# Key logits in two PSUM banks and one slot ahead, the keys' bias on ScalarE, two passes on GpSimd

## The chip, the cores and the metric

The kernel runs on one core of a Trainium2 chip. The metric is the device time of one execution in microseconds (us), as the median of several runs; lower is better. PE is TensorE, DVE is VectorE, ACT is ScalarE, POOL is GpSimd, and SP is the engine that issues most DMAs.

## What is computed

A post-norm decoder layer on 16 sequences of 64 tokens, 512 wide: a dequantized self attention, a cross attention and a ternary feed-forward network, each followed by the residual and a layer norm. The change touches only the cross attention:

```
qh = einsum('bcn,oc->bon', q, Wq)          # 8 heads of 64
kh = einsum('bcn,oc->bon', k, Wk)
qh = softmax(qh, axis=-2) * SCALE          # over the 64 of a head
kh = softmax(kh, axis=-1)                  # over the 512 of a row
context = einsum('bhdn,bhen->bhde', kh, vh)
out = einsum('bhde,bhdn->bhen', context, qh) ... Wo, + bo
norm = maximum(sqrt(sum(out * out, axis=1)), 1e-12)
x = layernorm(x + out / norm * g * sqrt(64))
```

## The kernel before

`decoder_layer` runs four blocks one after the other: `prepare_block`, `attention_block`, `cross_block` (the one that is changed) and `ffn_block`. In the profiled run `cross_block` computes from about 637 to 904 us.

`cross_block` goes through 8 tiles (`i`) of 8 slots each (`s` = 0 to 7, numbered on as `n = 8 i + s`). A tile is two batches of 512 columns, a slot is one block of 128 rows of one batch, so `n` also names an item. Every engine has its own function `slot(i, s, n)`, and `schedule` calls it for tiles 0 to 9 (two tiles more than there is data for, to drain). Each engine runs its queue strictly in the order in which `slot` writes it; engines are tied by counting semaphores, `wait_ge(name, count)`, and `reached` is the same wait, left out where the count is zero or less. The middle tiles 2 to 6 are a hardware loop (`Fori`), the others are written out.

An item passes through the engines so:

- PE in slot n: key logits `kl` (L970), query logits `ql` (L976), the context product `gm` of item n-2 (L999), the transposes `trk` of the keys of item n-1 (L1009) and `trp` of the queries of item n-3 (L1016). In slots 2 and 6 also `nb` with `u` (L1028), in slot 3 the attention product `ob` (L959), in slot 5 the sums of squares (L1040), in slot 0 the spread of the norms (L1048).
- DVE in slot n: `k_neg`, the negated row maximum (L1063); `q_rcp` of item n-2 (L1067), which waits until POOL has normalized item n-3, since there is one `q_rcp`; `k_bias` = `k_neg` times a scale (L1071); `q_max` (L1075), the subtraction into `p_q` (L1078), `q_sum` of item n-1 (L1087). In slots 2 and 6 also `m_sb` (L1098), in slot 5 `ss` (L1106), in slot 7 `rn_wide` (L1110, each norm copied 64 times) and the last pass of the layer norm into `x2_rows` (L1128), in slot 1 `y1` (L1115), in slots 4 and 5 the statistics.
- ACT in slot n: `p_t` of item n-4 out of PSUM (L1157), `e_k` = exp of the keys with `k_bias` (L1165, with a read of the accumulator behind it), in slots 1 and 5 `g_t` (L1171), `e_t` of item n-1 (L1177), exp of the queries in `p_q` (L1182). In slot 0 the halves `cs` and `xs` of the next batch (L1145, L1148), in slot 4 `o_sb` and `sq` out of `ob` (L1190, L1191), in slot 5 the scaling of `c_raw` (L1138), in slot 6 again `cs` and `xs`, for the next tile.
- POOL in slot n: `p_q` of item n-2 times `q_rcp` (L1225); in slots 1 and 6 the low halves `cs` and `xs` (L1213, L1217); in slot 2 the residual `z` (L1235); in slot 5 the powers `rn` (L1238) and `rstd` (L1242).

`kl` has one PSUM bank, so key logits n wait for exp n-1 (`k_exped`); `ql` has two, so query logits n wait for the subtraction of item n-2 (`q_shifted`).

Of the kernel before, what the change touches and what calls it, by code (L numbers as in the profile page):

```python
# [17 lines left out]
ALU = mybir.AluOpType  # L18
# [5 lines left out]
P = 128  # L24
# [805 lines left out]
def cross_block(nc, ins, keep, x1_dram, q_dram):  # L830
# [9 lines left out]
    with ExitStack() as ctx:  # L840
# [37 lines left out]
        kl = ps("kl", [P, D], F32)  # L878
        ql = ps("ql", [P, 2, D], F32)
# [17 lines left out]
        def schedule(eng, slot):  # L897

            def tile(i, slots):
                for s in range(slots):  # L900
                    slot(i, s, i * SLOTS + s)

            tile(0, SLOTS)
            tile(1, SLOTS)
            with eng.Fori(2, TILES - 1) as i:
                tile(i, SLOTS)
            tile(TILES - 1, SLOTS)
            tile(TILES, SLOTS)
            tile(TILES + 1, SLOTS)

        @block.sync
        def _(sp):
# [32 lines left out]
            tile(0, True, False)  # L945
            with sp.Fori(1, TILES - 1) as i:
                tile(i, False, False)
            tile(TILES - 1, False, True)
# [5 lines left out]
        def _(pe):  # L954
            def attend():

                for c in range(NT):
                    for b in range(2):
                        last = nc.tensor.matmul(ob[b * XD:(b + 1) * XD, :], m_sb[:, b, c, :], p_t[:, b, c, :],  # L959
                                                start=(c == 0), stop=(c == NT - 1))  # L960
                return last

            def slot(i, s, n):
                b, t = s // NT, s % NT
                seq = 2 * i + b
                if live(n, 0, ALL):
                    pe.wait_ge(m["c_split"], 2 * i + b + 1)
                    reached(pe, m["k_exped"], n)
                    for part, w in enumerate((wqk_hi, wqk_lo)):
                        last = nc.tensor.matmul(kl[:], w[:, 1, t * P:(t + 1) * P], cs[:, b, :],  # L970
                                                start=(part == 0), stop=(part == 1))
                    last.then_inc(m["k_logits"], 1)
                    pe.wait_ge(m["x_split"], 2 * i + b + 1)
                    reached(pe, m["q_shifted"], n - 1)
                    for part, w in enumerate((wqk_hi, wqk_lo)):
                        last = nc.tensor.matmul(ql[:, s % 2, :], xs[:, b, t * P:(t + 1) * P], w[:, 0, :],  # L976
                                                start=(part == 0), stop=(part == 1))
                    last.then_inc(m["q_logits"], 1)
# [72 lines left out]

            schedule(pe, slot)

        @block.vector
        def _(dve):
            nc.vector.memset(half8[:], -0.5).then_inc(m["half8_set"], 1)

            def slot(i, s, n):
                b, t = s // NT, s % NT
                if live(n, 0, ALL):  # L1060
                    dve.wait_ge(m["k_logits"], n + 1)
                    reached(dve, m["k_biased"], n)
                    nc.vector.tensor_reduce(k_neg[:], kl[:], AX.X, ALU.max, negate=True).then_inc(m["k_maxed"], 1)  # L1063
# [4 lines left out]
                if live(n, 0, ALL):  # L1068
                    dve.wait_ge(m["k_maxed"], n + 1)
                    reached(dve, m["k_exped"], n)  # L1070
                    nc.vector.tensor_scalar(k_bias[:], k_neg[:], k_scale, None, ALU.mult).then_inc(m["k_biased"], 1)  # L1071
                    dve.wait_ge(m["q_logits"], n + 1)
                    q3 = ql[:, s % 2, :].rearrange("p (h d) -> p h d", h=XH)
# [33 lines left out]
                if s == 7 and live(n, SLOTS, ALL):  # L1107
                    dve.wait_ge(m["rn_raw"], i)
                    reached(dve, m["rb_done"], i - 1)
                    nc.vector.tensor_copy(rn_wide[:].rearrange("p j (b o) -> p (j b) o", b=2),  # L1110
                                          rn[:, :, None].to_broadcast([P, SLOTS, XD])).then_inc(m["rn_done"], 1)
# [22 lines left out]
        def _(act):  # L1134
# [15 lines left out]
            def slot(i, s, n):  # L1150
# [9 lines left out]
                if live(n, 0, ALL):  # L1160
                    act.wait_ge(m["k_biased"], n + 1)
# [3 lines left out]
                    nc.scalar.activation(e_k[:, s % 2, :], kl[:], ACT.Exp, bias=k_bias[:], scale=k_scale,  # L1165
# [20 lines left out]
                if s == 4 and live(n, SLOTS, ALL):  # L1186
# [17 lines left out]
        def _(pool):  # L1204
# [16 lines left out]
            def slot(i, s, n):  # L1221
# [7 lines left out]
                if s == 6 and live(n, 0, ALL - SLOTS):  # L1229
                    split(i + 1, 0, n - 1)  # L1230
# [5 lines left out]
                if s == 5 and live(n, SLOTS, ALL):  # L1236
                    pool.wait_ge(m["ss_copied"], i)
                    nc.gpsimd.tensor_tensor(rn[:], ss[:], half8[:], ALU.pow).then_inc(m["rn_raw"], 1)  # L1238
                if s == 5 and live(n, 2 * SLOTS, ALL):
# [3 lines left out]
                                            ).then_inc(m["rstd_done"], 1)  # L1243

# [306 lines left out]
```

## Time and profile before

| | before |
|---|---|
| median of 3 runs | 1083.22 us (1082.75 to 1083.29) |
| the profiled execution | 1084.66 us |
| its span | 1082.9 us |
| busy over the span: PE, DVE, ACT, POOL | 958.1, 814.9, 497.8, 369.8 us |
| `kl` (L970), first to last start | 639.7 to 878.2 us |
| one tile of the loop, 788.45 to 819.50 | 31.05 us |

How to read it. "busy" is the time in which an engine computes; several engines work beside each other, so the sums overlap. The view that groups instructions by line gives count, busy time and mean of one, then how long the engine sat idle just before such an instruction, and what released it (`<-`). The view in order of time gives start, duration, engine, line, and in brackets the idle time before the instruction, where it is worth showing. Start times are from the start of the span. The start of one instruction to the start of the next on the same engine can be up to some 0.15 us shorter than the duration, as their ends overlap.

### The profile page before, as it was taken

Reading aid. Unit: us, or ns where it says so; the run is one execution under the profiler, and the core shown is the slowest. Engines: PE = TensorE matmul, PEld = TensorE weight load, DVE = VectorE, ACT = ScalarE, POOL = GpSimd, SP = SyncE. Lnnn points to the kernel's source line nnn. Section 1 sums busy time; section 2 is a strip of 40 time slices with the busy share of each in tenths; the row PEclk is TensorE's granted clock in tenths of the full one; section 3 lists DMA queues with packets and bytes.
Section 4 is the critical chain, followed back from the end, with each engine's and each line's share of the span. In section 5 each row is a group of like instructions: output and inputs, shape, how many; then the busy total and the mean of one; then the engine's idle time right before and its main releaser. Section 6 shows DMA issues by size and latency. Waiting matters only on the chain. (4 is left out here: it accounts for less than half of the span.)

```text
span 1082.9 us, 24456 instructions
## 1 busy us (share of the span) xinstructions
PE 958.1 (88%) x9131; PEld 624.0 (58%) x9131; DVE 814.9 (75%) x1489; ACT 497.8 (46%) x1332; POOL 369.8 (34%) x355
## 2 busy tenths in 40 slices
PE   2269999998999799999999859999989886999997
PEld 0257666776666577777776525555555554444443
DVE  6478888688888799999999739888888964434434
ACT  2146655433333333343433339778777852420330
POOL 1178888222222222222222225455445531000000
PEclk9989999999999899999999879999999997999999
DMA  9930000133334233232222212122222000001001
GB/s 356 415 148 2 2 2 21 38 102 118 99 99 127 69 100 102 75 105 91 92 82 82 92 51 75 38 69 68 68 68 63 30 31 1 1 1 39 1 1 39
DMA packets 42661, 82.87 MB, mean 77 GB/s; under 512 B 5600, under 2 KB 14176, under 8 KB 42432
## 3 DMA queue, kind: packets, MB, share of 16 engines
q1 hardware_dynamic: 41072, 80.48, 22.1%
q8 instruction: 66, 1.08, 0.4%
q10 hardware_dynamic: 1488, 1.02, 0.4%
q14 instruction: 35, 0.29, 0.1%
HBM read 70.99 MB, written 10.49 MB: 75 GB/s over the span
## 5 line engine op out<-in xcount | busy, mean ns | idle before, releaser
L471 PE MATMUL pj<-keep_xt_hi,keep_weights 128*128 128x128 f16 x2560 | 235.7, 221 | 19.2 <-DVE by_sin L656 15.9
L471 PE MATMUL pj<-keep_xt_lo,keep_weights 128*128 128x128 f16 x1280 | 225.8, 221 | 0.0
L471 PEld LDWEIGHTS pj<-keep_xt_hi,keep_weights 128*128 128x128 f16 x2560 | 198.6, 99 | 45.5 <-DVE by_sin L656 24.1
L763 ACT ACTIVATE probs<-probs,neg_max 128x64 f32<-128x64 f32 x256 | 85.9, 336 | 233.4 <-DVE neg_max L671 233.4
L808 POOL TENSOR_TENSOR rot<-by_cos,by_sin 128x640 f32<-128x640 f32 x64 | 98.8, 1543 | 231.2 <-DVE by_sin L656 231.2
L545 PE MATMUL oacc<-keep_weights,c_hi 128*128 128x512 f16 x512 | 155.4, 386 | 2.5 <-DVE c_lo L688 2.5
L471 PEld LDWEIGHTS pj<-keep_xt_lo,keep_weights 128*128 128x128 f16 x1280 | 126.6, 99 | 0.0
L656 DVE TENSOR_TENSOR by_sin<-pj,keep_sin 64x640 f32<-64x640 f32 x128 | 105.2, 822 | 1.7
L1225 POOL TENSOR_TENSOR p_q<-p_q,q_rcp 128x512 f32<-128x512 f32 x64 | 66.8, 1044 | 98.0 <-DVE q_rcp L1067 96.2
L545 PE MATMUL oacc<-keep_weights,c_lo 128*128 128x512 f16 x256 | 98.7, 385 | 0.0
L545 PEld LDWEIGHTS oacc<-keep_weights,c_hi 128*128 128x128 f16 x512 | 47.1, 99 | 51.4 <-DVE c_lo L688 3.1
L1165 ACT ACTIVATE e_k<-kl,k_bias,keep_xfac 128x512 f32<-128x512 f32 x64 | 50.2, 784 | 33.1 <-DVE k_bias L1071 32.9
L1063 DVE TENSOR_REDUCE k_neg<-kl 128x1 f32<-128x512 f32 x64 | 43.9, 686 | 27.0 <-PE kl L970 26.2
L817 POOL TENSOR_TENSOR probs<-probs,rcp 128x256 f32<-128x256 f32 x64 | 39.3, 614 | 66.2 <-DVE rcp L681 66.2
L1439 POOL TENSOR_TENSOR frstd<-fveps,keep_neg_half 128x1 f32<-128x1 f32 x8 | 4.5, 557 | 164.2 <-DVE fveps L1393 164.2
L688 DVE TENSOR_TENSOR c_lo<-pv,c_hi 128x512 f16<-128x512 f32 x64 | 44.2, 691 | 19.2 <-ACT c_hi L772 19.1
L653 DVE TENSOR_TENSOR by_cos<-pj,keep_cos 128x640 f32<-128x640 f32 x64 | 52.3, 817 | 8.2 <-PE pj L471 7.3
L698 DVE TENSOR_TENSOR qk_lo<-rot,qk_hi 128x640 f16<-128x640 f32 x64 | 57.9, 905 | 0.0
L798 POOL TENSOR_TENSOR keep_weights<-ffn_in,keep_weights 128x512 f16<-128x512 f32 (+1 forms) x42 | 44.6, 1068 | 34.1 <-ACT keep_weights L739 28.4
L1376 DVE SCALAR_TENSOR_TENSOR h<-up_ps,keep_up_s,silu 128x512 f32<-128x512 f32 x32 | 24.0, 750 | 38.9 <-PE up_ps L1316 34.3
L478 PE MATMUL pj<-keep_weights,keep_xt_hi 128*128 128x128 f16 x512 | 52.5, 226 | 0.0
L558 PE MATMUL pv<-probs_t,v_rows 64*128 64x256 f32 x256 | 45.5, 431 | 5.5 <-DVE probs L664 3.6
(218 smaller groups left out, 2342.9 us busy)
## 6 DMA issues: line engine op xcount, KB each, us to landing
ffn_in<-in_ffn_w SPq DMA_DIRECT2D x96, 256.0 KB, 3.0
keep_weights<-in_w_int SPq DMA_DIRECT2D x32, 640.0 KB, 18.7
ternary_scratch<-q_out SPq DMA_DIRECT2D x48, 128.0 KB, 1.8
keep_ffn_q<-ternary_scratch SPq DMA_DIRECT2D x24, 256.0 KB, 4.0
keep_weights<-in_x_rows SPq DMA_DIRECT2D x1, 2048.0 KB, 11.2
x_res<-in_x_rows SPq DMA_DIRECT2D x8, 256.0 KB, 2.7
x_scratch<-keep_x_out SPq DMA_DIRECT2D x8, 256.0 KB, 2.1
ffn_in<-in_c_rows SPq DMA_DIRECT2D x8, 256.0 KB, 2.7
```

What stands on the lines that cost most here:

```text
L471: last = nc.tensor.matmul(pj[:, at:at + HD], w[:, g, k, at:at + HD], xs[:, k * P:(k + 1) * P], start=(k == 0 and part == 0), stop=(k == KT ...
L478: last = nc.tensor.matmul(pj[:, QK:PC], xs[:, k * P:(k + 1) * P], w[:, g, k, QK:PC], start=(k == 0 and part == 0), stop=(k == KT - 1 and p ...
L545: last = nc.tensor.matmul(oacc[:, t % 2, :], cs[:, m % 2, cols], w[:, g, h, PC:WC], start=(g == 0 and h == 0 and part == 0), stop=(g == GR ...
L558: last = nc.tensor.matmul(pv[:, b, 0:HS], v_rows[rows, m % NV, :], probs_t[rows, :], start=True, stop=True)
L653: nc.vector.tensor_tensor(by_cos[:].rearrange("p (h t) -> p h t", h=heads), src, cos[:, None, :].to_broadcast([P, heads, P]), ALU.mult)
L656: last = nc.vector.tensor_tensor(out[a:a + HALF], src[b:b + HALF], sin[b:b + HALF, None, :].to_broadcast([HALF, heads, P]), ALU.mult)
L698: nc.vector.tensor_tensor(qk_lo[:], rot[:], qk_hi[:], ALU.subtract).then_inc(qk_split, 1)
L763: last = nc.scalar.activation(probs[:, cols], probs[:, cols], ACT.Exp, bias=neg_max[:, h:h + 1], accum_out=psum_row[:, h:h + 1])
L798: nc.gpsimd.tensor_tensor(weights[:, g, k, 1, a:b], ring[j % RING][:, 0:b - a], weights[:, g, k, 0, a:b], ALU.subtract).then_inc(lo_done, 1)
L808: nc.gpsimd.tensor_tensor(rot[:].rearrange("p (b h q) -> p h b q", b=2, h=GH + 1), by_cos[:].rearrange("p (h b q) -> p h b q", h=GH + 1, b=2),
L1165: nc.scalar.activation(e_k[:, s % 2, :], kl[:], ACT.Exp, bias=k_bias[:], scale=k_scale, accum_out=z_k[:, b, t:t + 1]).then_inc(m["k_exped" ...
L1225: nc.gpsimd.tensor_tensor(p3, p3, q_rcp[:, :, None].to_broadcast([P, XH, XD]), ALU.mult).then_inc(m["q_normed"], 1)
```

## The change

- `kl` gets two banks and `ql` one. A new helper `key_logits(n)` issues the key logits; PE issues those of item n+1 at the head of slot n, those of item 0 ahead of everything. Key logits n now wait for exp n-2. Query logits n wait for the subtraction of item n-1.
- `k_bias` moves from DVE to ACT, as an ACTIVATE of one column per row right ahead of `e_k`; `e_k` waits for it. `k_neg` n+1 on DVE now waits for `k_bias` n on ACT.
- On ACT the scaling of `c_raw` moves from slot 5 to slot 4 (behind `sq`), the halves of the next tile from slot 6 to slot 5.
- On POOL the low halves of the next tile move from slot 6 to slot 5, behind that slot's `p_q` and ahead of `rn` and `rstd`. `rn_wide` (slot 6) and the last pass of the layer norm (slot 7) move from DVE to POOL.
- The hardware loops over the middle tiles of `cross_block` are written out.

```
-        kl = ps("kl", [P, D], F32)
-        ql = ps("ql", [P, 2, D], F32)
+        kl = ps("kl", [P, 2, D], F32)
+        ql = ps("ql", [P, D], F32)
...
-            tile(0, SLOTS)
-            tile(1, SLOTS)
-            with eng.Fori(2, TILES - 1) as i:
+            for i in range(TILES + 2):
                 tile(i, SLOTS)
-            tile(TILES - 1, SLOTS)
-            tile(TILES, SLOTS)
-            tile(TILES + 1, SLOTS)
...
+            def key_logits(n):
+                seq, t, b = n // NT, n % NT, n // NT % 2
+                pe.wait_ge(m["c_split"], seq + 1)
+                reached(pe, m["k_exped"], n - 1)
+                for part, w in enumerate((wqk_hi, wqk_lo)):
+                    last = nc.tensor.matmul(kl[:, n % 2, :], w[:, 1, t * P:(t + 1) * P], cs[:, b, :],
+                                            start=(part == 0), stop=(part == 1))
+                last.then_inc(m["k_logits"], 1)
...
+                if live(n, 0, ALL - 1):
+                    key_logits(n + 1)
                 if live(n, 0, ALL):
-                    pe.wait_ge(m["c_split"], 2 * i + b + 1)
-                    reached(pe, m["k_exped"], n)
+                    pe.wait_ge(m["x_split"], 2 * i + b + 1)
+                    reached(pe, m["q_shifted"], n)
...
-                    dve.wait_ge(m["k_maxed"], n + 1)
-                    reached(dve, m["k_exped"], n)
-                    nc.vector.tensor_scalar(k_bias[:], k_neg[:], k_scale, None, ALU.mult).then_inc(m["k_biased"], 1)
...
-                if s == 7 and live(n, SLOTS, ALL):
-                    dve.wait_ge(m["rn_raw"], i)
-                    reached(dve, m["rb_done"], i - 1)
-                    nc.vector.tensor_copy(rn_wide[:].rearrange("p j (b o) -> p (j b) o", b=2),
-                                          rn[:, :, None].to_broadcast([P, SLOTS, XD])).then_inc(m["rn_done"], 1)
...
-                if s == 7 and live(n, 2 * SLOTS, ALL):
-                    dve.wait_ge(m["rstd_done"], i - 1)
-                    nc.vector.tensor_scalar(x2_rows[:, bass.ds(i - 2, 1), :].rearrange("p t d -> p (t d)"), z[:],
-                                            mv[:, 0:1], rstd[:], ALU.subtract, ALU.mult).then_inc(m["y_done"], 1)
...
+                    act.wait_ge(m["k_maxed"], n + 1)
+                    reached(act, m["k_exped"], n)
+                    nc.scalar.activation(k_bias[:], k_neg[:], ACT.Copy, scale=k_scale).then_inc(m["k_biased"], 1)
                     act.wait_ge(m["k_biased"], n + 1)
...
+                if s == 4 and live(n, 0, ALL - SLOTS):
+                    scale_context(i + 1)
                 if s == 5 and live(n, 0, ALL - SLOTS):
-                    scale_context(i + 1)
-                if s == 6 and live(n, 0, ALL - SLOTS):
                     split(i + 1, 0)
...
-                if s == 6 and live(n, 0, ALL - SLOTS):
+                if s == 5 and live(n, 0, ALL - SLOTS):
                     split(i + 1, 0, n - 1)
...
+                if s == 6 and live(n, SLOTS, ALL):
+                    pool.wait_ge(m["rn_raw"], i)
+                    reached(pool, m["rb_done"], i - 1)
+                    nc.gpsimd.tensor_copy(rn_wide[:].rearrange("p j (b o) -> p (j b) o", b=2),
+                                          rn[:, :, None].to_broadcast([P, SLOTS, XD])).then_inc(m["rn_done"], 1)
...
+                if s == 7 and live(n, 2 * SLOTS, ALL):
+                    pool.wait_ge(m["rstd_done"], i - 1)
+                    nc.gpsimd.tensor_scalar(x2_rows[:, i - 2, :], z[:],
+                                            mv[:, 0:1], rstd[:], ALU.subtract, ALU.mult).then_inc(m["y_done"], 1)
```

## Rows read from the trace of the kernel before

**Rows 1.** Instructions grouped by line, 620 to 900 us; idle and its releasers behind.

```profile
L1165 ACT ACTIVATE e_k<-kl,k_bias,keep_xfac 128x512 f32<-128x512 f32 x64 | 50.2, 784 | 33.1 <-DVE k_bias L1071 32.9
...
L1063 DVE TENSOR_REDUCE k_neg<-kl 128x1 f32<-128x512 f32 x64 | 43.9, 686 | 27.0 <-PE kl L970 26.2
...
L1110 DVE COPY rn_wide<-rn 128x512 f32<-128x512 f32 x8 | 5.7, 718 | 1.5 <-POOL rn L1238 1.5
...
L1128 DVE TENSOR_SCALAR keep_x_rows<-z,mv,rstd 128x512 f32 (+1 forms) x7 | 3.8, 536 | 0.1
```

**Rows 2.** One tile: length, busy (x) of PE, PEld, DVE, ACT, POOL; PEclk, DMA.

```profile
788.45:819.50 31.05, 28.18 (x209) 17.38 (x209) 27.14 (x63) 24.71 (x50) 16.33 (x16) 1.00 0.18 59
```

**Rows 3.** Order of time, PE: slots 0, 1, 4 of tile 4, slot 0 of tile 5.

```profile
788.45 0.39 PE L970 MATMUL kl<-cs,keep_wqk_hi 128*128 128x512 f16 x1 [0.45 <-ACT e_k L1165]
...
792.56 0.39 PE L970 MATMUL kl<-cs,keep_wqk_hi 128*128 128x512 f16 x1 [0.57 <-ACT e_k L1165]
...
806.09 0.39 PE L970 MATMUL kl<-cs,keep_wqk_hi 128*128 128x512 f16 x1
...
807.64 0.66 PE L1009 MATMUL trk<-keep_ident,e_k 128*128 128x128 f32 x4
...
819.50 0.39 PE L970 MATMUL kl<-cs,keep_wqk_hi 128*128 128x512 f16 x1 [0.44 <-ACT e_k L1165]
```

**Rows 4.** Order of time, ACT, slots 4 to 6 of the same tile.

```profile
808.48 0.59 ACT L1177 ACTIVATE e_t<-trk 128x512 f32<-128x512 f32 x1
...
810.88 0.59 ACT L1157 ACTIVATE p_t<-trp 128x512 f32<-128x512 f32 x1
811.36 0.79 ACT L1165 ACTIVATE e_k<-kl,k_bias,keep_xfac 128x512 f32<-128x512 f32 x1
...
813.68 0.75 ACT L1138 ACTIVATE keep_c_raw<-keep_c_raw,keep_xfac 128x512 f32<-128x512 f32 x1
814.30 0.62 ACT L1157 ACTIVATE p_t<-trp 128x512 f32<-128x512 f32 x1
...
816.62 0.64 ACT L1145 ACTIVATE cs<-keep_c_raw 64x512 f16<-64x512 f32 x1
```

**Rows 5.** The page's costliest groups: a short ACTIVATE of another block.

```profile
L763 ACT ACTIVATE probs<-probs,neg_max 128x64 f32<-128x64 f32 x256 | 85.9, 336 | 233.4 <-DVE neg_max L671 233.4
```

**Rows 6.** Order of time, POOL, slots 5 to 7 of the same tile.

```profile
813.32 1.65 POOL L1238 TENSOR_TENSOR rn<-ss,half 128x8 f32<-128x8 f32 x1 [1.23 <-DVE ss L1106]
...
815.46 1.04 POOL L1225 TENSOR_TENSOR p_q<-p_q,q_rcp 128x512 f32<-128x512 f32 x1
817.33 1.16 POOL L1213 TENSOR_TENSOR cs<-keep_c_raw,cs 64x512 f16<-64x512 f32 x1 [0.83 <-ACT cs L1145]
...
819.88 1.04 POOL L1225 TENSOR_TENSOR p_q<-p_q,q_rcp 128x512 f32<-128x512 f32 x1 [0.16 <-POOL xs L1217]
```

**Rows 7.** Order of time, DVE: a slot of tile 1, slot 7 of tile 4, drain.

```profile
667.43 0.20 DVE L1067 RECIPROCAL q_rcp<-q_sum 128x8 f32<-128x8 f32 x1
667.55 0.20 DVE L1071 TENSOR_SCALAR k_bias<-k_neg,keep_xfac 128x1 f32<-128x1 f32 x1
...
669.59 0.68 DVE L1063 TENSOR_REDUCE k_neg<-kl 128x1 f32<-128x512 f32 x1
...
818.25 0.20 DVE L1067 RECIPROCAL q_rcp<-q_sum 128x8 f32<-128x8 f32 x1
...
884.38 0.20 DVE L1067 RECIPROCAL q_rcp<-q_sum 128x8 f32<-128x8 f32 x1 [0.43 <-POOL p_q L1225]
```

**Rows 8.** Order of time, ACT: slot 0 of tile 4, to the head of slot 1.

```profile
791.64 0.78 ACT L1165 ACTIVATE e_k<-kl,k_bias,keep_xfac 128x512 f32<-128x512 f32 x1 [1.59 <-DVE k_bias L1071]
...
794.81 0.60 ACT L1157 ACTIVATE p_t<-trp 128x512 f32<-128x512 f32 x1
```

**Rows 9.** Order of time, PE, tile 1 (written out): heads of slots 2 and 4.

```profile
672.66 0.38 PE L970 MATMUL kl<-cs,keep_wqk_hi 128*128 128x512 f16 x1 [0.27 <-ACT e_k L1165]
...
682.25 0.39 PE L970 MATMUL kl<-cs,keep_wqk_hi 128*128 128x512 f16 x1
```

More of the change, by code:

```diff
@@ L944, in _ @@
             sp.dma_start(keep["down_s"][:], ins["down_s"].to_broadcast([P, D])).then_inc(m["tables_in"], 16)
[L945 to L948, printed above, removed]
+            for i in range(TILES):
+                tile(i, i == 0, i == TILES - 1)
             residual_rows(TILES - 1)
@@ L965, in slot @@
                 seq = 2 * i + b
+                if live(n, 0, ALL - 1):
+                    key_logits(n + 1)
                 if live(n, 0, ALL):
-                    pe.wait_ge(m["c_split"], 2 * i + b + 1)
-                    reached(pe, m["k_exped"], n)
+                    pe.wait_ge(m["x_split"], 2 * i + b + 1)
+                    reached(pe, m["q_shifted"], n)
                     for part, w in enumerate((wqk_hi, wqk_lo)):
[L970 to L976, printed above, removed]
+                        last = nc.tensor.matmul(ql[:], xs[:, b, t * P:(t + 1) * P], w[:, 0, :],
                                                 start=(part == 0), stop=(part == 1))
@@ L1050, in slot @@
                     last.then_inc(m["rb_done"], 1)
+            key_logits(0)
             schedule(pe, slot)
@@ L1062, in slot @@
                     reached(dve, m["k_biased"], n)
-                    nc.vector.tensor_reduce(k_neg[:], kl[:], AX.X, ALU.max, negate=True).then_inc(m["k_maxed"], 1)
+                    nc.vector.tensor_reduce(k_neg[:], kl[:, n % 2, :], AX.X, ALU.max, negate=True).then_inc(m["k_maxed"], 1)
                 if live(n, 2, ALL):
@@ L1068, in slot @@
                 if live(n, 0, ALL):
-                    dve.wait_ge(m["k_maxed"], n + 1)
-                    reached(dve, m["k_exped"], n)
-                    nc.vector.tensor_scalar(k_bias[:], k_neg[:], k_scale, None, ALU.mult).then_inc(m["k_biased"], 1)
                     dve.wait_ge(m["q_logits"], n + 1)
-                    q3 = ql[:, s % 2, :].rearrange("p (h d) -> p h d", h=XH)
+                    q3 = ql[:].rearrange("p (h d) -> p h d", h=XH)
                     reached(dve, m["q_shifted"], n)
@@ L1164, in slot @@
                         reached(act, m["r_k_done"], 2 * i + b - 1)
-                    nc.scalar.activation(e_k[:, s % 2, :], kl[:], ACT.Exp, bias=k_bias[:], scale=k_scale,
+                    nc.scalar.activation(e_k[:, s % 2, :], kl[:, n % 2, :], ACT.Exp, bias=k_bias[:], scale=k_scale,
                                          accum_out=z_k[:, b, t:t + 1]).then_inc(m["k_exped"], 1)
```

## The prediction, made blind

> **What bounds the kernel now.** I read first the groups by line, then busy time over one tile, then the same tile in order of time, engine by engine. The groups by line show what the change aims at [rows 1]: ACT waited 32.9 us for `k_bias` in all, DVE 26.2 us for the key logits; those waits overlap work of others and can't be added. Over one tile of the loop no engine is alone at its limit: of 31.05 us PE is busy 28.18, DVE 27.14, ACT 24.71 and POOL 16.33 [rows 2]. So the tile is set by a chain that goes through several engines. PE loses time where the key logits wait for `e_k`, 0.45, 0.57 and 0.44 us at the slots shown [rows 3]. The clock is at full speed over the tile [rows 2]. The tile in order of time is the basis of the sum: 788.45 to 819.50, 31.05 us [rows 3].
>
> The slots repeat tile by tile, so I walk the changed queues through one period and compare. The origin, T = 0, is the start of PE's work in slot 4, right behind `ob`, at 806.09 before [rows 3]. There, key maximum and bias of item 4 lie ready or are quick, and PE, DVE and ACT all start afresh.
>
> **The change, part by part.**
>
> *Key logits a slot ahead.* Behind `ob` PE still has to compute the query logits before DVE gets on, and DVE must read them in slot order. The key maximum, 0.69 us, is then already done. That brings DVE forward by some 0.4 us in slot 4, and nothing late in the tile hangs on it. The bank taken from `ql` costs nothing on this path except where DVE is late (below), as the subtraction is otherwise done before PE comes.
>
> *ACT from T to the next tile's `cs`.* PE's `trk` starts 1.55 after T and takes 0.66, so `e_t` starts at 2.25 [rows 3]. Before, from that `e_t` at 808.48 to the scaling of `c_raw` at 813.68 ACT is in one run of work, 5.20 us [rows 4]; 0.15 of it was a wait for DVE behind `e_t` and goes. The scaling, 0.62 from its start to the next [rows 4], now stands ahead of `p_t` of slot 5, and `k_bias` of slot 5 is new. Its price: the nearest row is a 64-column ACTIVATE with one operand read per row, 0.336 [rows 5]; against the 0.784 of `e_k` with 512 columns [rows 1] a column is 0.001, so one column costs about 0.27. `e_k` must wait for its end, some 0.03 more: I take 0.30, with 0.20 (the short DVE form, [rows 7]) and 0.40 as bounds. `cs` then starts at 2.25 + 5.20 - 0.15 + 0.62 + 0.30 = 8.22. Before it was at 816.62, that is 10.53 [rows 4]; so the halves come 2.3 earlier, as the change wants. On the short ACTIVATE the Trainium skill, "ScalarE: Activation LUTs", section What ACT_TABLE_LOAD costs, has 186 ns plus 0.833 ns a column, and about 93 ns more for each per-row operand, an estimate of 0.28 for `k_bias`; its rules for authors give a multiplication to VectorE. By it the period below is 0.01 to 0.03 shorter for each `k_bias` on the chain.
>
> *POOL in slot 5.* This is the part that decides. POOL's queue was `p_q`, `rn`, `rstd`, `p_q` of item 4, `cs`, `xs`; it becomes `p_q`, `cs`, `xs`, `rn`, `rstd`, `p_q` of item 4, `rn_wide`. So `rn`, ready at about 7.3 before and after, and the multiplication of item 4 are queued behind a wait for ACT's `cs`. From ACT's `cs` to POOL's is 0.71 (816.62 to 817.33), `cs` and `xs` take 2.55 to the next start, `rn` and `rstd` 2.14, the multiplication 1.04 [rows 4, 6]. Item 4 is normalized at 8.22 + 0.71 + 2.55 + 2.14 + 1.04 = 14.66. Two wait for it: PE's `trp` in slot 7, and DVE, since `q_rcp` of item 5 may only be written then. That second wait exists in the drain of before, where DVE stood 0.43 idle for POOL's `p_q` and started 0.10 behind its end [rows 7]. In the tile before, this reciprocal started at 818.25, T + 12.16, without a wait [rows 7]. Now it starts at 14.76, 2.6 later, and `q_max`, the subtraction and `q_sum` stand behind it.
>
> *From there round to `ob`.* In a written-out tile DVE goes from reciprocal to the next `k_neg` in 2.16 (667.43 to 669.59), of which `k_bias` is 0.12 and goes [rows 7]: `k_neg` of slot 0 starts at 16.80. It no longer has `rn_wide` and the last pass ahead of it, means 0.72 and 0.54 [rows 1], which pays back about half of the 2.6. `k_neg` takes 0.69 and a hop of 0.04, `k_bias` 0.30: `e_k` at 17.83. From `e_k` to `p_t` of slot 1 is 3.17 in slot 0 [rows 8], `p_t` to the next step 0.48 [rows 4], `k_bias` 0.30: `e_k` of item 1 at 21.78. PE's key logits of slot 2 came 0.92 after an `e_k` started (791.64 to 792.56) [rows 3, 8], and those of item 3 now wait for just this `e_k`: 22.70. From that slot's head to the one behind `ob` PE needs 9.59 (672.66 to 682.25, a written-out tile) [rows 9]: T' = 22.70 + 9.59 = 32.29. The period goes from 31.05 to 32.3, 1.25 us longer. The terms that the rest can move: three `k_bias` at -0.1 to +0.1 each, and 0.3 less in slot 0 if ACT's short gaps there close. So +0.6 to +1.6.
>
> *`rn_wide` and the last pass on POOL, in the loop.* No row shows either form on POOL. The nearest are a 128x512 product with two inputs, 1.04, and at the far end `rn`, 1.65; below, nothing less than DVE's 0.54 is likely [rows 1, 6]. I take 1.04. `rn_wide` starts at 14.6; even at 1.65 the multiplication behind it ends by 17.3, just as DVE asks at 17.4 for item 6. The last pass follows, and the item behind it, asked for at 20.0, is done by 20.0 even with both at 1.65 (18.8 with both at 1.04). Both are hidden by POOL's own slack in slots 7 and 0; without that cover each would cost its own 1.04. The Trainium skill, "GPSIMD Engine Reference", section Engine selection, has two-input elementwise work about twice as slow there as on VectorE; by it the last pass, at 0.54 on DVE, is an estimate of 1.1, which changes nothing in the loop.
>
> *Loops written out.* The tiles before that were written out differ from looped ones by a few tenths. I took the written-out rows where I could [rows 7, 9] and add nothing. More code must be loaded; I cost that at nothing, since written-out tiles show no stall, bounded by +3 us for the whole run.
>
> *The ends.* Six periods run from `ob` of tile 1 to `ob` of tile 7: 6 x 1.25 = +7.5. Tile 0 has neither `ob` nor `rn`; its slots lose `k_bias` on DVE, 0.12 each, some 0.4 in sum after what ACT adds. Tile 7 has no halves to make: -0.1. In the drain everything is serial: `rn_wide` now waits for `rstd` (2.14 less the 1.65 of `rn`, 0.5) and costs 1.04 in place of 0.72, the last pass 1.04 in place of 0.54: +1.3 [rows 1, 6]; about 0.7 comes back as the last `q_sum` no longer queues behind those two. Together +0.1, with -1 to +2 as bounds.
>
> Sum: 7.5 + 0.1 = +7.6 us. On the profiled execution (1084.66, span 1082.9) that gives a span of 1090.5; on the median of the runs, 1083.22, which is 1.44 lower than the profiled one, 1090.8.
>
> **The rivals.**
>
> *POOL's queue has slack that I don't see* (on the faster side). If item 4 were normalized in time, DVE's reciprocal of slot 7 would start at about 13.06, when `m_sb` and `k_neg` are through, 1.7 earlier, and so would all that follows: a period of 30.6, 6 x -0.45 + 0.1 = -2.6, 1080.6 us. For it: POOL is busy only 16.33 of 31.05 [rows 2]. Against: it is in order, and every term is a measured row.
>
> *DVE is the bound and only DVE.* Then each tile saves 8 x 0.12 + 0.72 + 0.54 = 2.2 us [rows 1, 7], over seven tiles -15.5, 1067.7. For it: DVE's busy 27.14 and its long row of work. Against: PE is busy 28.18 of 31.05, which leaves 2.9 at most, and `k_bias` only moves to an engine that is busy 24.71 [rows 2].
>
> *No change.* The late `p_q` costs about what the shorter DVE queue gives: it needs `cs` on POOL some 1.2 us earlier than I have it, a period within 0.3 of the old one, 1081 to 1085.4.
>
> *The change is worse*: `k_bias` on ACT costs 0.5 or more, as its drain breaks up the overlap of the ACTIVATEs around it. It stands three times on the chain; from 0.5 on each it adds 0.6 a tile, 1094.5.
>
> *Not what it says:* the key logits come early but DVE still waits behind `ob`, now for the query logits. I hold this for true in every case; it is in the sum.
>
> **How the numbers follow.** Forecast, slower by the late `p_q`: 0.62, own range 1086.5 to 1093.5. Worse: 0.08. No change: 0.10. POOL with slack: 0.12. DVE alone: 0.08. A measurement of this kernel tells about 0.2%, 2.2 us, from no change: slower 0.70, same 0.10, faster 0.20. The range of 1080 to 1094 leaves out DVE alone, most of the worse case and a little of the others, under 0.2 in all.
>
> **What would show it.** Right: DVE idle before `q_rcp` with POOL's `p_q` as releaser, about 1.5 us once a tile, in slot 7; POOL's order `cs`, `xs`, `rn`, `rstd`, `p_q` without a gap; a period near 32.3; ACT's `k_bias` 0.2 to 0.3 long; DVE's wait for `kl` gone and one for `ql` behind `ob`, about 2 us. Wrong: a period under 31, no idle before `q_rcp`, or a stall whose releaser is `k_bias` in every slot, or gaps put down to issue at tile starts.

## The result, and the profile after

The changed kernel is slower: 1095.99 us, median of 4 runs (1094.03 to 1096.6), beside 1082.99 (1082.73 to 1083.29) for the kernel before. The ratio is 1.0117, 95% interval 1.0099 to 1.0134. The profiled execution took 1096.6 us with a span of 1094.8, against 1084.66 and 1082.9 before. The predicted sign holds; the time is 5.2 us above the predicted 1090.8 and 2 above the range.

The groups by line of the kernel after, 620 to 920 us (busy, mean ns of one | idle before, releaser), answer to [rows 1]:

```profile
L1215 POOL TENSOR_TENSOR p_q<-p_q,q_rcp 128x512 f32<-128x512 f32 x64 | 66.6, 1041 | 83.7 <-DVE q_rcp L1066 83.5
L1155 ACT ACTIVATE e_k<-kl,k_bias,keep_xfac 128x512 f32<-128x512 f32 x64 | 49.8, 778 | 2.1
...
L1062 DVE TENSOR_REDUCE k_neg<-kl 128x1 f32<-128x512 f32 x64 | 43.8, 684 | 5.3 <-PE kl L953 4.8
...
L1071 DVE TENSOR_REDUCE q_max<-ql 128x8 f32<-128x512 f32 x64 | 42.6, 666 | 27.1 <-PE ql L974 27.1
...
L1150 ACT ACTIVATE k_bias<-k_neg,keep_xfac 128x1 f32<-128x1 f32 x64 | 18.9, 296 | 14.6 <-DVE k_neg L1062 14.4
...
L1241 POOL TENSOR_SCALAR keep_x_rows<-z,mv,rstd 128x512 f32<-128x512 f32 x8 | 16.6, 2080 | 0.2
...
L1066 DVE RECIPROCAL q_rcp<-q_sum 128x8 f32<-128x8 f32 x64 | 12.5, 196 | 8.8 <-POOL p_q L1215 8.5
...
L1232 POOL COPY rn_wide<-rn 128x512 f32<-128x512 f32 x8 | 4.9, 607 | 0.0
```

Both waits that the change aimed at have mostly left their lines. DVE's 27.0 us before `k_neg` fell to 5.3, but the same engine now waits 27.1 before `q_max`, two instructions on. ACT's 33.1 before `e_k` fell to 2.1, and 14.6 of it stands before `k_bias`. DVE's 8.5 before `q_rcp`, for POOL's `p_q`, is nearly all new.

Busy time over one tile, from the work behind one `ob` to that behind the next. [Rows 2] go from slot 0 to slot 0, which is one whole tile too. (The trace has item 40 at 788.45, so the tile that the rows call 4 is tile 5, counted from 0; no sum changes by it.)

```profile
812.93:845.48 32.55, 28.15 (x211) 17.37 (x209) 24.75 (x52) 26.84 (x57) 18.87 (x17) 1.00 0.19 60
```

DVE lost 2.4 us of work a tile (27.14 to 24.75), ACT and POOL gained 2.1 and 2.5, PE's stayed, and the tile is 1.5 longer. The same tile in order of time shows why. POOL, slots 5 to 7:

```profile
821.96 1.15 POOL L1203 TENSOR_TENSOR cs<-keep_c_raw,cs 64x512 f16<-64x512 f32 x1 [3.52 <-ACT cs L1132]
823.18 1.16 POOL L1207 TENSOR_TENSOR xs<-keep_x_raw,xs 64x512 f16<-64x512 f32 x1
824.42 1.66 POOL L1228 TENSOR_TENSOR rn<-ss,half 128x8 f32<-128x8 f32 x1
826.05 0.55 POOL L1237 TENSOR_TENSOR rstd<-veps,keep_neg_half 128x1 f32<-128x1 f32 x1
826.57 1.04 POOL L1215 TENSOR_TENSOR p_q<-p_q,q_rcp 128x512 f32<-128x512 f32 x1
827.55 0.60 POOL L1232 COPY rn_wide<-rn 128x512 f32<-128x512 f32 x1
828.12 1.04 POOL L1215 TENSOR_TENSOR p_q<-p_q,q_rcp 128x512 f32<-128x512 f32 x1
829.15 2.08 POOL L1241 TENSOR_SCALAR keep_x_rows<-z,mv,rstd 128x512 f32<-128x512 f32 x1
831.19 1.04 POOL L1215 TENSOR_TENSOR p_q<-p_q,q_rcp 128x512 f32<-128x512 f32 x1
```

And DVE, behind `ob` and in slot 7:

```profile
814.00 0.69 DVE L1071 TENSOR_REDUCE q_max<-ql 128x8 f32<-128x512 f32 x1 [2.63 <-PE ql L974]
...
825.40 0.69 DVE L1062 TENSOR_REDUCE k_neg<-kl 128x1 f32<-128x512 f32 x1
827.71 0.20 DVE L1066 RECIPROCAL q_rcp<-q_sum 128x8 f32<-128x8 f32 x1 [1.61 <-POOL p_q L1215]
...
829.73 0.68 DVE L1062 TENSOR_REDUCE k_neg<-kl 128x1 f32<-128x512 f32 x1
830.33 0.19 DVE L1066 RECIPROCAL q_rcp<-q_sum 128x8 f32<-128x8 f32 x1
```

POOL stood idle 3.52 us for ACT's `cs`, with `rn` queued behind it; then five operations ran without a gap, the last of which normalized item 4 by 827.61, and DVE's reciprocal was held 1.61 for just that. The wait is not the same in every tile. Over the six periods from `ob` 1 on it is 1.08 in the first, 1.61 or 1.62 in two, and 0.92 or 0.93 in three:

```profile
795.16 0.20 DVE L1066 RECIPROCAL q_rcp<-q_sum 128x8 f32<-128x8 f32 x1 [0.92 <-POOL p_q L1215]
```

In those three TensorE's clock had fallen for 3.4 us ahead of the wait (last section), and the tile is no longer for it: what the slow stretch took, the wait gave back.

Where the 11.9 us of the two spans lie, by starts on PE in order of time (`ob` k is the attention product that stands in tile k). Below, the head is the stretch from the first `kl` to `ob` 1, a period is the time from one `ob` to the next, and the drain is the stretch from `ob` 8 to the feed forward's first transpose:

| stretch | before | after | difference |
|---|---|---|---|
| to the first `kl` | 639.74 | 638.61 | -1.1 |
| first `kl` to `ob` 1 | 38.92 | 41.06 | +2.1 |
| `ob` 1 to `ob` 7, six periods | 185.82 | 194.77 | +8.95 |
| `ob` 7 to `ob` 8 | 24.52 | 24.15 | -0.4 |
| `ob` 8 to the feed forward's first transpose | 15.40 | 17.68 | +2.3 |
| the rest | 178.50 | 178.53 | 0.0 |

Single executions differ by some microseconds in stretches that no edit touches, so the experiments below are read by these stretches first and by their times second.

### The profile page after: what moved, and what is told of

It is laid out like the page before. It is cut to its first block and busy times, and to the rows that moved or that the text cites. A ratio compares the mean times of both kernels' runs of the same rounds, so it can differ in the third digit from the quotient of the medians.

```text
span 1094.8 us, 24069 instructions
## 1 busy us (share of the span) xinstructions
PE 961.5 (88%) x9131; PEld 626.9 (57%) x9131; DVE 796.9 (73%) x1409; ACT 513.8 (47%) x1396; POOL 389.9 (36%) x371
## 3 DMA queue, kind: packets, MB, share of 16 engines
q10 hardware_dynamic: 1488, 1.02, 0.4%
## 5 line engine op out<-in xcount | busy, mean ns | idle before, releaser
L471 PE MATMUL pj<-keep_xt_hi,keep_weights 128*128 128x128 f16 x2560 | 236.4, 222 | 17.9 <-DVE by_sin L656 14.6
L1071 DVE TENSOR_REDUCE q_max<-ql 128x8 f32<-128x512 f32 x64 | 42.6, 666 | 27.1 <-PE ql L974 27.1
L1014 PE MATMUL trp<-keep_ident,p_q 128*128 128x128 f32 x256 | 39.8, 278 | 17.3 <-ACT p_t L1144 13.0
```

Source lines behind the costliest of these rows:

```text
L471: last = nc.tensor.matmul(pj[:, at:at + HD], w[:, g, k, at:at + HD], xs[:, k * P:(k + 1) * P], start=(k == 0 and part == 0), stop=(k == KT ...
```

## The experiments

Each ratio stands beside runs of the kernel before on the same chip. Where one period is given, it is the most common of the six. The diffs are cut; `...` stands for lines left out.

**1. What the length of the code costs.** The kernel before with its loops written out.

```diff
-            tile(0, SLOTS)
-            tile(1, SLOTS)
-            with eng.Fori(2, TILES - 1) as i:
+            for i in range(TILES + 2):
                 tile(i, SLOTS)
-            tile(TILES - 1, SLOTS)
...
```

> The kernel before with nothing but its loops over the middle tiles of the cross block written out. My theory: a few short gaps of the looped tiles go, 0 to 0.3 us a tile, 1081.5 to 1083. Rival (the longer code has to be loaded and costs time, which would explain the part of the loss that lies at the ends): 1085 or more, with idle time put down to issue in the cross block.

1082.56, ratio 1.0001 (0.9987 to 1.0016), period 30.81 against 31.06, head 38.91, drain 15.39. The longer code costs nothing that these runs can tell; this kernel is the base for the single parts below.

**2. POOL's order.** After, with `rn` and `rstd` put back ahead of the halves.

```diff
-                if s == 5 and live(n, 0, ALL - SLOTS):
-                    split(i + 1, 0, n - 1)
...
                                             ).then_inc(m["rstd_done"], 1)
+                if s == 5 and live(n, 0, ALL - SLOTS):
+                    reached(pool, m["rn_raw"], i)
+                    reached(pool, m["rstd_done"], i - 1)
+                    split(i + 1, 0, n - 1)
```

> The changed kernel, but on POOL in slot 5 the powers rn and rstd come ahead of the low halves cs and xs again. My theory (the late p_q of item 4 sets the tile, through the single q_rcp that DVE may not overwrite): rn then runs while POOL waits for ACT's cs anyway, so p_q of item 4 ends 1.6 to 2.1 us earlier in the tile, DVE's idle before q_rcp in slot 7 (0.9 to 1.6 us a tile in the changed kernel) goes to under 0.2, and the tile shrinks from 32.55 to about 31.0 us. Six such tiles: 9 us less, 1086.5 to 1088. Rival (k_bias on ACT and its drains are the price): the order on POOL hardly matters, over 1094.

1090.16, ratio 1.0075 (1.0052 to 1.0097), periods 31.26 to 31.63 against 32.55 (the three over 31.6 have a stretch of slow clock, the three of 31.26 have none). That is short of the expected 31.0 and of 1086.5 to 1088: not all of the wait went, and the slow stretches cost 0.35 each. On POOL and then DVE, in order of time:

```profile
786.04 1.66 POOL L1226 TENSOR_TENSOR rn<-ss,half 128x8 f32<-128x8 f32 x1 [2.05 <-DVE ss L1102]
787.67 0.55 POOL L1235 TENSOR_TENSOR rstd<-veps,keep_neg_half 128x1 f32<-128x1 f32 x1
788.35 1.16 POOL L1203 TENSOR_TENSOR cs<-keep_c_raw,cs 64x512 f16<-64x512 f32 x1
789.59 1.16 POOL L1207 TENSOR_TENSOR xs<-keep_x_raw,xs 64x512 f16<-64x512 f32 x1
790.82 1.04 POOL L1215 TENSOR_TENSOR p_q<-p_q,q_rcp 128x512 f32<-128x512 f32 x1
```

```profile
791.97 0.20 DVE L1066 RECIPROCAL q_rcp<-q_sum 128x8 f32<-128x8 f32 x1 [0.31 <-POOL p_q L1215]
```

POOL no longer idles for `cs` and `rn` runs in that time. The wait before `q_rcp` shrinks from 1.61 to 0.31, and the period with it.

**3. The wait without its cause.** After, with two buffers for `q_rcp`; POOL's order stays as bad as it is.

```diff
-                    reached(dve, m["q_normed"], n - 2)
-                    nc.vector.reciprocal(q_rcp[:], q_sum[:]).then_inc(m["q_inverted"], 1)
+                    reached(dve, m["q_normed"], n - 3)
+                    nc.vector.reciprocal(q_rcp[:, n % 2, :], q_sum[:]).then_inc(m["q_inverted"], 1)
...
```

> The changed kernel with two buffers for q_rcp: DVE's reciprocal of item 5 waits for p_q of item 3 and no longer of item 4; POOL's order stays. My theory: DVE's idle before q_rcp goes, but PE's transpose of item 4 still waits for the late p_q, so only a part comes back: a tile of about 31.4 us in place of 32.55, 1089 (1087 to 1091). If DVE's wait is no part of the price, nothing changes: over 1094. If it is the whole of it, as much comes back as with the order on POOL put right: 1086 to 1087.

1090.11, ratio 1.0073 (1.005 to 1.0096), periods 31.4 to 31.6, no wait before `q_rcp` anywhere. As expected. The late `p_q` costs through DVE's wait: with `p_q` as late as before and that wait gone, a tile is 1 us shorter. Order and buffer give about the same, since they remove the same wait.

**4. The last pass back on DVE.**

```diff
-                    pool.wait_ge(m["rstd_done"], i - 1)
-                    nc.gpsimd.tensor_scalar(x2_rows[:, i - 2, :], z[:],
...
+                    dve.wait_ge(m["rstd_done"], i - 1)
+                    nc.vector.tensor_scalar(x2_rows[:, i - 2, :], z[:],
...
```

> The changed kernel with the last pass of the layer norm back on DVE, at the end of slot 7. That pass takes 2.08 us on POOL in the changed kernel's profile, twice what I allowed. My theory: in the loop it stands behind p_q of item 5 and is covered, while on DVE it puts 0.45 us back ahead of k_neg of slot 0, on the chain: +0.4 us a tile, +2.5; in the drain, where everything is serial, it gives back 1.5. Net +1, within 2 us of the changed kernel. Rival (POOL's 2.08 us a tile is what made the kernel slower than forecast): 6 times 1 to 2 us less, under 1090.

1097.61, ratio 1.0154 (1.0128 to 1.018): the period is 33.0, 0.45 longer, and the drain 16.02, 1.66 shorter. So the move to POOL helps the loop and hurts the drain, both as expected. The operation takes 2.08 us on POOL (above). On DVE, in the drain of this experiment, it took 0.80 once, beside POOL's `rn_wide`, and 0.55 once:

```profile
907.10 0.80 DVE L1119 TENSOR_SCALAR keep_x_rows<-z,mv,rstd 128x512 f32<-128x512 f32 x1 [1.98 <-POOL rstd L1241]
...
913.69 0.55 DVE L1119 TENSOR_SCALAR keep_x_rows<-z,mv,rstd 128x512 f32<-128x512 f32 x1 [0.67 <-POOL rstd L1241]
```

**5. The keys' bias back on DVE,** and then this together with POOL's order (experiment 2).

```diff
+                    dve.wait_ge(m["k_maxed"], n + 1)
+                    reached(dve, m["k_exped"], n)
+                    nc.vector.tensor_scalar(k_bias[:], k_neg[:], k_scale, None, ALU.mult).then_inc(m["k_biased"], 1)
...
-                    act.wait_ge(m["k_maxed"], n + 1)
-                    reached(act, m["k_exped"], n)
-                    nc.scalar.activation(k_bias[:], k_neg[:], ACT.Copy, scale=k_scale).then_inc(m["k_biased"], 1)
```

> The changed kernel with k_bias back on DVE, behind q_rcp; all else as changed. My theory: three k_bias of 0.33 us (0.29 and the hop) leave ACT's part of the chain: cs, and with it the late p_q, come 0.33 earlier, and e_k of item 1 about 0.75 earlier in all, for 0.12 a slot on DVE. A tile of about 31.8 us in place of 32.55, 1091 to 1092. Rival (k_bias on ACT is free, as ACT is not the busiest engine): no change or slower by the 0.12 a slot, 1095 to 1101.

> Both of these: rn and rstd ahead of cs and xs on POOL in slot 5, and k_bias back on DVE. If the two prices add as I think (1.0 to 1.3 us a tile for the order, measured, and some 0.6 for k_bias), the tile is 30.4 to 30.8 us, what the kernel before with its loops written out has (30.81), and the time 1084 to 1086, the rest being head and drain. If they are one and the same slack, the tile stays at 31.3 or more, 1089.

The first: 1095.9, ratio 1.0116 (1.0092 to 1.0139). Four of its six periods are 0.55 shorter than the same ones of after (31.48 against 32.02, and three times 32.00 against 32.55); two are at 33.10 and 32.72, where TensorE's clock fell for a while (last section). The median gained nothing, and missed the expected 1091 to 1092; where the clock is not in the way, the bias on ACT costs 0.55 a tile, of the 0.75 expected. Both: 1087.91, ratio 1.0046 (1.003 to 1.0063), period 31.06, where 30.4 to 30.8 and 1084 to 1086 were expected: the wait before `q_rcp` is 0.65 here against 0.31 in experiment 2, as DVE is there earlier. The bias on ACT still costs 0.2 a tile, 31.26 against 31.06.

**6. The halves later.** After, with ACT's scaling of `c_raw` again in slot 5 and the halves in slot 6, on ACT and on POOL.

```diff
-                if s == 4 and live(n, 0, ALL - SLOTS):
+                if s == 5 and live(n, 0, ALL - SLOTS):
                     scale_context(i + 1)
-                if s == 5 and live(n, 0, ALL - SLOTS):
+                if s == 6 and live(n, 0, ALL - SLOTS):
                     split(i + 1, 0)
...
-                if s == 5 and live(n, 0, ALL - SLOTS):
+                if s == 6 and live(n, 0, ALL - SLOTS):
                     split(i + 1, 0, n - 1)
```

> The changed kernel with the scaling of c_raw back in slot 5 and the halves back in slot 6, on ACT and POOL. POOL's p_q of item 4 is then early again, so DVE's idle before q_rcp in slot 7 goes; but the key logits of the next tile's item 0, now issued at the head of PE's slot 7, must wait for cs, about 2 us. My theory: tile of 31.6 to 31.8 us, 1090 to 1092: the early key logits need the early halves, and either place costs. Rival (moving the halves was a plain mistake that the early key logits didn't need): 31.0 or less, under 1087.

1096.94, ratio 1.0122 (1.0095 to 1.0149). The periods alternate, 31.76 and 33.14. PE in one tile of 33.14:

```profile
725.26 1.06 PE L1026 MATMUL nb<-u,g_t 128*128 128x128 f32 x8
728.69 0.39 PE L953 MATMUL kl<-cs,keep_wqk_hi 128*128 128x512 f16 x1 [2.38 <-POOL cs L1203]
...
729.36 0.63 PE L974 MATMUL ql<-keep_wqk_lo,xs 128*128 128x512 f16 x1
729.92 1.12 PE L997 MATMUL gm<-e_t,c_t 128*64 128x128 f32 x8
730.97 1.12 PE L1007 MATMUL trk<-keep_ident,e_k 128*128 128x128 f32 x4
```

The key logits of the next tile now wait 2.38 for the halves in slot 7, in tiles of both lengths: looking a slot ahead makes the halves due a slot earlier. 31.76 is what was expected. Each tile of 33.14 has a stretch of slow clock right behind that wait, in which the matmuls of one group go from 0.66 to 1.12, and is 1.4 longer. The median misses the expected 1090 to 1092 by that.

**7. The key logits ahead, alone,** on the base of experiment 1; bias, halves, spread and last pass as before.

```diff
-        kl = ps("kl", [P, D], F32)
-        ql = ps("ql", [P, 2, D], F32)
+        kl = ps("kl", [P, 2, D], F32)
+        ql = ps("ql", [P, D], F32)
...
+                if live(n, 0, ALL - 1):
+                    key_logits(n + 1)
...
-                    reached(pe, m["q_shifted"], n - 1)
+                    reached(pe, m["q_shifted"], n)
```

> The kernel before, loops written out, with only the key logits in two banks and a slot ahead, ql in one; k_bias, rn_wide and the last pass on DVE, halves in slot 6. My theory: PE stands at the head of slot 7 for the next tile's cs, about 2 us once a tile, and what the early key logits save elsewhere (0.4 us behind ob) doesn't pay for it: a tile of 31.2 to 31.7 us against 30.81, 1085 to 1088. Rival (the early key logits are worth what DVE waited for them, 26 us in all): under 1075.

1089.02, ratio 1.0051 (1.0032 to 1.0069), period 31.43 (twice over 32) against the base's 30.81. The expected 31.2 to 31.7 holds; the time is 1 above the expected 1085 to 1088. The part that names the change is itself a loss, 0.6 a tile. PE, slot 7:

```profile
793.25 0.39 PE L953 MATMUL kl<-cs,keep_wqk_hi 128*128 128x512 f16 x1 [2.01 <-POOL cs L1212]
```

From 680 to 880 us PE waited 6.9 for `e_k` before its key logits in the base and 1.1 here, but 12.6 for `cs`. The bank taken from `ql` costs nothing by itself: before the query logits PE waited 0.0 here and 0.0 in experiment 3. In the changed kernel it waited 3.7 there for DVE, and that went with the wait before `q_rcp`.

**8. Spread and last pass back on DVE,** on the kernel with both edits of experiments 2 and 5 (the second diff there); what is left of the change is `kl` ahead and the halves in slot 5, with the loops written out. The edit is that of experiment 4 and the same for `rn_wide`.

> After, with POOL's order mended, the keys' bias back on DVE, and the norms' spread and the layer norm's last pass back on DVE as well; what is left of the change is the key logits a slot ahead and POOL's halves in slot 5. Theory (DVE's queue from ob to the keys' minimum sets the period): the two operations put 0.43 and 0.54 back on it, of which the 0.65 us that q_rcp waits now hides a part, so the period is 31.4 to 32.0 against 31.06 with them on POOL; the drain returns to 15.4 from 17.7; 1087 to 1091. Rival (the moves to POOL give the loop nothing): period 31.06, drain 15.4, about 1085.5.

1089.0, ratio 1.0053 (1.0032 to 1.0074), period 31.83 (32.20 in two tiles in which the clock fell) against 31.06, drain 15.40. Both as expected. Beside the base's 30.81 what is left costs 1.0 a tile. The two operations on POOL are worth 0.77 a tile in the loop and cost 2.3 in the drain.

**9. Two buffers for `q_rcp` as well, and the drain's two operations on DVE.** The first kernel is experiment 5's second with the edit of experiment 3. The second adds, for the last tile alone:

```diff
+                if s == 7 and live(n, SLOTS, ALL) and i == TILES:
...
+                    nc.vector.tensor_copy(rn_wide[:].rearrange("p j (b o) -> p (j b) o", b=2),
...
+                if s == 7 and live(n, 2 * SLOTS, ALL) and i == TILES + 1:
...
+                    nc.vector.tensor_scalar(x2_rows[:, i - 2, :], z[:],
```

> After, with POOL's order mended, the keys' bias back on DVE, and two buffers for q_rcp. Theory: the 0.65 us that q_rcp still waits in each tile (with POOL's order and the bias mended) goes, so the period falls from 31.06 to 30.5 and the time from 1087.9 to about 1084.5. Rival (something beside the wait binds, such as DVE's wait for the query logits behind ob): the period stays at 31.0, 1088.

> The kernel with POOL's order mended, the bias on DVE and two buffers for q_rcp, with the last tile's spread and its layer norm's last pass on DVE. Theory: only the drain changes, from 17.7 to 15.4, 2.3 us less than without this edit: 1081.5 to 1083. Rival (the drain is late through the clock or the key logits ahead, not through POOL's operations): 17.7, no difference.

The first: 1082.56, ratio 1.0 (0.9982 to 1.0017), period 30.40, no wait before `q_rcp`: 0.66 gained, the wait to the digit. The time is 2 below the expected 1084.5, and its profiled execution had an early clock in the head (below). The second: 1080.9, ratio 0.9984 (0.9972 to 0.9997), drain 15.43 against 17.68. Of its periods four are 30.4 and two 31.4; both of these have a stretch of slow clock, which hides part of the 2.25 in the time. The two kernels also settle the head. It is 38.25 in the first, where every other kernel with the key logits ahead has 39.7 to 42.2. PE's first key logits in it, the clock (third number from the right) up to its rise and behind it, and the same up to the rise in the second kernel and in before:

```profile
639.12 0.61 PE L953 MATMUL kl<-cs,keep_wqk_hi 128*128 128x512 f16 x1 [7.92 <-POOL cs L1203]
...
642.18 0.38 PE L953 MATMUL kl<-cs,keep_wqk_hi 128*128 128x512 f16 x1 [0.32 <-ACT e_k L1155]
```

```profile
639.12:641.70 2.58, 2.58 (x6) 0.73 (x6) 0.90 (x2) 0.53 (x1) 1.15 (x1) 0.50 0.33 102
641.90:647.00 5.10, 3.56 (x44) 2.00 (x44) 5.00 (x9) 3.73 (x9) 2.05 (x2) 1.00 0.01 3
```

```profile
637.70:647.10 9.40, 8.81 (x50) 4.08 (x50) 6.58 (x13) 4.67 (x9) 3.44 (x3) 0.50 0.12 37
```

```profile
639.74:649.10 9.36, 8.37 (x48) 3.77 (x48) 6.37 (x11) 4.81 (x9) 3.45 (x3) 0.50 0.15 38
```

Read so in every profile, the clock's rise and the head (both in us from the first key logits) are:

| kernel | clock rises | head |
|---|---|---|
| no key logits ahead: experiment 1; before; experiment 10 | 8.9; 9.5; 11.3 | 38.91; 38.92; 39.42 |
| ahead, bias on DVE: experiment 9, first; second; experiments 5 (both) and 8 | 2.7; 9.5; 12.5 | 38.25; 39.74; 40.40 to 40.45 |
| ahead, bias on ACT: experiment 4; 2 and 3; after | 9.3; 11.2; 12.5 | 40.09; 40.58; 41.06 |

By this table the 2.1 by which the changed kernel's head is longer come apart: 0.8 with the key logits ahead (and the halves in slot 5) at the same rise (39.74 against 38.92), 0.7 with the later rise (40.4 against 39.74), and 0.6 with the bias on ACT (41.06 against 40.4; at a rise of 9.3 to 9.5 it is 0.35, 40.09 against 39.74). Experiments 6 and 7, whose halves are in slot 6, stand apart with 42.24 and 40.94. Each profile is one execution; the heads of kernels that share a row and a rise differ by at most 0.05.

**10. Spread and last pass on POOL, alone,** on the base of experiment 1, `rn_wide` in slot 6 ahead of the halves, and both on DVE for the last tile.

```diff
+                if s == 6 and live(n, SLOTS, ALL) and i < TILES:
...
+                    nc.gpsimd.tensor_copy(rn_wide[:].rearrange("p j (b o) -> p (j b) o", b=2),
...
+                if s == 7 and live(n, 2 * SLOTS, ALL) and i < TILES + 1:
...
+                    nc.gpsimd.tensor_scalar(x2_rows[:, i - 2, :], z[:],
```

> The kernel before, loops written out, with one part of the change alone: the norms' spread on POOL in slot 6, ahead of the halves, and the layer norm's last pass on POOL in slot 7, but both on DVE for the last tile. No key logits ahead, the bias on DVE. Theory (DVE's slot 7 is on the path from ob to the next kl): 0.43 and 0.54 leave DVE's queue, while the spread's 0.6 us on POOL comes ahead of the halves that kl waits for; the period is 30.0 to 30.4 against 30.8, the drain 15.4, 1077.5 to 1080. Rival (the spread on POOL delays the halves and these kl by as much as DVE gains): 30.8 or above, 1082 to 1084.

1076.01, median of 6 (1073.17 to 1076.85), beside 1082.78 on the same chip: ratio 0.9925 (0.9907 to 0.9943). It beats both kernels, and is below the expected 1077.5 to 1080. One tile, and POOL and DVE in it:

```profile
770.22:799.89 29.67, 28.04 (x210) 17.38 (x209) 26.02 (x60) 24.89 (x49) 18.93 (x17) 1.00 0.19 63
```

```profile
777.36 1.66 POOL L1237 TENSOR_TENSOR rn<-ss,half 128x8 f32<-128x8 f32 x1 [1.22 <-DVE ss L1099]
...
780.50 0.61 POOL L1225 COPY rn_wide<-rn 128x512 f32<-128x512 f32 x1
781.47 1.15 POOL L1206 TENSOR_TENSOR cs<-keep_c_raw,cs 64x512 f16<-64x512 f32 x1 [0.37 <-ACT cs L1138]
...
784.96 2.08 POOL L1245 TENSOR_SCALAR keep_x_rows<-z,mv,rstd 128x512 f32<-128x512 f32 x1
```

```profile
785.08 0.20 DVE L1060 RECIPROCAL q_rcp<-q_sum 128x8 f32<-128x8 f32 x1
```

The period is 29.67 against 30.81, and six times that difference is 6.8, as much as the median is lower. `rn_wide` fills time in which POOL waited for ACT's `cs` (0.83 before [rows 6], 0.37 now), so the halves are not later, and DVE finds its reciprocal free (in one of the six tiles it waited 0.30, and that one is 29.96). Here DVE's two operations were on the path, 1.14 of the 1.25 that they have in [rows 1]. In the changed kernel the same move was joined with others that cost more: the key logits ahead, the bias on ACT, and POOL's order in slot 5.

## Why the prediction was right in its sign and short in its size

**The late `p_q`: right.** From T = 812.93 the walk was, predicted and measured: ACT's `cs` 8.22 and 8.26, item 4 normalized 14.66 and 14.68, `q_rcp` 14.76 and 14.78, `k_neg` of slot 0 at 16.80 and 16.80, `e_k` 17.83 and 17.85. Experiments 2 and 3 take the wait away in two ways and get about 1 us a tile back each. The rival without the wait, at a period of 30.6, shows a step that failed: with the wait gone (experiment 3) the period is 31.4. The forecast gave the wait all of the loss and let the key logits ahead cost nothing ("nothing late in the tile hangs on it"); alone they cost 0.6 a tile (experiment 7).

**The period's size: 1.25 predicted, 1.49 measured.** The failed terms stand behind `e_k` of slot 0. From `p_t` of slot 1 to the next step was taken at 0.48 and measured 0.63 (833.93 to 834.56), so that `e_k` of item 1 came at 21.95 where 21.78 was predicted. From there to `kl` of slot 2 was taken at 0.92 and measured 1.02: 22.97 against 22.70. The last stretch held (9.58 against 9.59), and the end is 32.55 against 32.29. Over six periods that is +8.95 in place of +7.5, 1.45 of the miss. `k_bias`, taken at 0.30, lasts 0.296 in the mean, and from its start to that of `e_k` it is 0.32 to 0.34 on the chain: a small part of the miss. The Trainium skill, "ScalarE: Activation LUTs", section What ACT_TABLE_LOAD costs, gave an estimate of 0.28, and the trace agrees within 0.02.

**The last pass on POOL: taken at 1.04, bounded by 1.65, measured 2.08.** This is a failed term, and its bounds failed too. In the loop it is mostly covered, though not as the prediction had it: the multiplication behind it starts at 831.19, 0.7 after its reciprocal is there; DVE's next reciprocal, at 832.91, still did not wait. In the drain nothing covers it: 2.08 in place of 0.55 is +1.5, and `rn_wide`, behind `rstd` and at 0.61 in place of the 0.43 that it took in the drain before, some +0.6. That is nearly all of the 2.3 by which the drain grew. For the two stretches behind `ob` 7 together +0.5 was predicted, -0.1 for tile 7, +1.3 and -0.7; they came out at -0.4 and +2.3, +1.9. Experiments 4 and 9 give back 1.66 and 2.25. The Trainium skill, "GPSIMD Engine Reference", section Engine selection, has two-input elementwise work there about twice as slow as on VectorE; the prediction took the last pass for such work, but it has one 128x512 operand and two that are read per row. Its measured ratio is 3.8, 2.08 against 0.55, and the measurement decides. On `rn_wide`, an operation with one input, the ratio in the drain is 1.4, 0.61 against 0.43.

**The head: predicted at -0.4, measured +2.1.** The step "lose `k_bias` on DVE, 0.12 each, some 0.4 in sum after what ACT adds" failed: by the table of experiment 9 the bias on ACT costs the head 0.35 to 0.6 where the clock rises at the same time, and gains nothing. The key logits ahead, taken at nothing, cost it 0.8, and the later rise of the clock, which the sum left out, 0.7. What sets the moment of the rise stays open. The time up to the first `kl`, -1.1, was not in the sum either, and no edit reaches it.

**Sum.** 5.2 us were missed: by spans, +11.9 against +7.6, that is 1.45 in the periods and 2.8 at the ends (+2.9 against +0.1), and a further 0.9 by which the medians differ more than the two profiled executions do.

**The longer code at nothing: right** (experiment 1). **The waits: right.** `k_neg`'s wait for `kl` behind `ob` went and one of 2.63 for `ql` came in its place, as the fifth rival said. What the prediction did not do is to price the looking ahead by itself: it said that the halves come earlier "as the change wants" and not that they are due a slot earlier as well. Experiments 6 and 7 show that price.

**The rivals.** DVE alone as the bound is refuted for the changed kernel, whose DVE does 2.4 us less a tile and is slower. In the kernel before, DVE's slot 7 is on the path, though (experiment 10): the rival held a true part that the forecast used only as a pay-back inside the late `p_q`. "Worse through `k_bias`" needed 0.5 or more for each; it took 0.296, though even so the bias on ACT costs 0.55 a tile (experiment 5).

## What to carry to other kernels

When a wait is moved, look for the next instruction of the same engine that needs the same producer: here 27 us left `k_neg` and stood before `q_max`. When work is placed ahead of a wait in an in-order queue, ask what was queued behind it; a small operation that is ready (`rn`) belongs ahead of the wait. And take a change of several parts apart: the two passes on POOL, with the drain's left on DVE, are worth 0.75% alone, and the other parts hid it. Work off the busiest engine is cheap in the loop, where it is covered, and dear in a drain, where it is not; the two can be placed differently.

## What the runs showed of the hardware

A pass of 128x512 in fp32 with two operands read per row took 2.08 to 2.12 us on POOL in every run, and 0.53 to 0.55 on DVE but for one at 0.80; the product of two 128x512 tiles took 1.04 on POOL. Here the form counted for more than the number of elements.

TensorE's granted clock fell to its lower level (1.2 of 2.4 GHz) in the loop in the profiles of after and of experiments 2 to 9, but for experiment 5's second and experiment 9's first. It did not in those of before and of experiments 1 and 10. Each such stretch was 3.4 us long. In the profile of after there are three:

```profile
722.82:726.23 3.41, 3.41 (x18) 2.22 (x17) 2.98 (x8) 3.38 (x9) 1.85 (x2) 0.50 0.00 0
787.66:791.07 3.41, 3.41 (x16) 1.85 (x15) 2.88 (x9) 3.38 (x8) 1.58 (x2) 0.50 0.02 7
852.46:855.87 3.41, 3.41 (x17) 1.69 (x17) 2.39 (x8) 3.38 (x8) 1.29 (x2) 0.51 0.00 0
```

The engine had last waited 1.17 us for `p_t`, up to 1.7 ahead of the first of them, and in experiment 6 2.38 for `cs`, up to 0.5 ahead. That the wait brings the fall about is not shown: tiles of experiment 6 with the same 2.38 have none. What a slow stretch costs depends on what follows it. In after it costs nothing, as the wait before `q_rcp` behind it is 0.9 and not 1.6. In experiment 5's first kernel a stretch ahead of that wait costs nothing too (0.59 left of 1.61), and the two behind it make the tile 1.1 and 0.7 longer. Where no such wait is left in the tile it costs from 0.2 (experiment 3) to 1.4 (experiment 6). Why it falls in one tile and not in the next of the same shape was not settled.
